# A recommendation tower on one core: paired Gram matmuls, copies by partition group, and a gather queue that no longer waits for TensorE

## The chip, the core and the metric

The kernel runs on one core of a Trainium2 chip. The metric is the device time of one launch in microseconds. Times in the text are in us unless another unit is written.

## What is computed

The batch has 2048 samples. For each one 26 embedding rows of 64 numbers are gathered from 26 tables. The steps that matter here, with shapes for the whole batch:

```
e = stack(tbl_f[ids[:, f]] for f in 26)                      # 2048 x 26 x 64, gathered
x = layer_norm(dense @ Wd.T)                                 # 2048 x 128
y = layer_norm(einsum('bnd,ed->bne', e, Ws))                 # norm over e = 128
y = layer_norm(einsum('bne,pn->bep', y, Wsi))                # norm over p = 32
T = concatenate([x, y transposed])                           # 2048 x 33 x 128
Z = einsum('bnd,bmd->bnm', T, T)                             # the 33 x 33 Gram matrix of each sample
z = layer_norm(Z[:, lower triangle] @ Wl.T)[:384 of 512]     # 528 pairs in
h = relu(concatenate([z, dense]) @ W_top1 + b_top1)          # 512
h = relu(h @ W_top2 + b_top2); out = h @ W_top3              # 256, then 1
```

Everything is in 32-bit floats.

## The kernel before

The batch is cut into 16 tiles of 128 samples. All engines run one hand-written software pipeline in steps of a quarter of a tile. A step is numbered h; there are 78 of them, and tile t passes stage S in step h = 4t + S. The constants at the top of the file (MEASURE 1, PROJECT 6, PAIRS 11 and so on) are these stages. In every step each engine walks through its own list of helpers in a fixed order, written out in the loop `for h in range(QUARTERS)` of its block. An engine executes its instructions in that order; semaphores are all that ties the engines together, and a wait at the head of one helper holds back every helper that stands behind it on that engine.

The steps repeat with period four. This text calls them by what runs in them beside the common work:
- **step A** (h = 1, 5, 9, ...): the batch of eight features, the layer norm after the interaction (`moments_o`, `recip_o`, `scale_o`, `interact_back`, `copy_z`), the first half of layer 1, and the last part of the shuffle;
- **step B** (h = 2, 6, ...): the transposes of the dense input, `copy_dt`, the first `normalize`, the second half of layer 1;
- **step C** (h = 3, 7, ...): the norm of the dense branch (`moments_x`, `recip_x`, `scale_x`), `by_sample`, `pair_rows`, `copy_zt`, layer 2;
- **step D** (h = 4, 8, ...): `dense_back`, `copy_x`, the second `normalize`, layer 3, `interact`, and the first part of the shuffle.

The common work of a step has three parts, which belong to three different quarters of tiles:
- **ab, measure**: GpSimd has gathered 6 or 8 features (L254, one indirect DMA for each feature). TensorE transposes them (L311), ScalarE copies them to SBUF (L487), TensorE multiplies them with a Gram matrix of the weights (`norms`, L320), and VectorE gets the variance from that (L742, L746). After every second batch `bound_n`, `deviation_n` and `normalize` (L762) scale the embeddings into `nrm`. `shuffle` (L770) transposes `nrm` in blocks of 32 x 32 into `byn`, so that features lie on partitions, four groups of 32.
- **bc, project**: for 32 samples `mix_features` (L329) mixes the features into `b_mix`, `copy_mixed` (L513, ScalarE) brings that to SBUF, `project` (L341) multiplies with the weights into `b_y`, `add_bias` (L775, VectorE) copies it out, `square_y` (L518, ScalarE), `variance` (L782, VectorE), `deviation_y` (L498, ScalarE) and `scale` (L787, L790, VectorE) normalize it into `V`.
- **cc, gram**: for the 32 samples of the step before, `gram` (L353) takes one 128 x 34 block of `V` for each sample (32 projected rows, the dense row `x`, and ones) and multiplies its first 32 columns with the whole block. Four samples stand side by side in column groups of 32. `copy_zs` (L524, ScalarE) copies the result of the 32 samples with one instruction of 128 x 272, and writes it with a stride of 32 elements.

Once per tile `by_sample` (L800, L803, L805) transposes the copied Gram matrices so that the samples lie along the free axis, and the rest of the network follows.

TensorE's list in a step is `dense_back`, `dense_transposes`, `mix_features`, `transposes`, `gram`, `project`, `interact_back`, `norms`, then the layers. VectorE's is `moments_o`, `moments_x`, `shuffle`, `by_sample`, `recip_o`, `recip_x`, `add_bias`, `norms`, `variance`, `normalize`, `by_sample`, `scale`, `shuffle`. ScalarE's is `copy_x`, `copy_mixed`, `copy_embt`, `deviation_x`, `deviation_o`, `copy_zs`, `scale_x`, `scale_o`, `copy_dt`, `copy_z`, `square_y`, `deviation_n`, `deviation_y`, then the copies of the layers. GpSimd gathers only. Before a batch it waits until the embeddings two tiles back are normalized, and, in the line below, until TensorE has done `norms` of the batch two before:

```
after(pool, nrm_ready, 2 * (t - 2) + b // 2 + 1)
after(pool, gw_done, 4 * t + b - 1)
```

There are seven PSUM tiles for all of this (`b_a`, `b_mix`, `b_y`, `b_z`, `b_x`, `b_l0`, `b_l1`), `b_y` with two banks.

## Time and profile before

| | us |
|---|---|
| median of 3 runs | 730.78 (727.78 to 732.14) |
| profiled execution | 729.7 |
| its span, first to last instruction | 727.9 |

| engine | busy, us | share of the span | instructions |
|---|---|---|---|
| TensorE matmul (PE) | 545.1 | 75% | 6955 |
| TensorE weight load (PEld) | 413.6 | 57% | 6955 |
| VectorE (DVE) | 522.9 | 72% | 769 |
| ScalarE (ACT) | 293.0 | 40% | 666 |
| GpSimd (POOL) | 443.5 | 61% | 422 |

The mean granted clock of TensorE is 0.923 of its full rate. A 32-bit matmul shows as two MATMUL records, so "x8" is four matmuls. Busy times count each moment once, so where instructions of an engine overlap, the next one starts before the sum of the durations. "Idle before" in square brackets is the time for which an engine had nothing running just before the row, and the name behind it is what the profile takes to have released it; "issue" there means that the profile shows no releaser. DMA_INDIRECT is the time GpSimd takes to write the descriptors of one gather, not the transfer.

### The profile page before, as it was taken

How to read it: one execution, taken by the hardware profiler on the slowest of the kernel's cores; microseconds unless marked ns; L12 is line 12 of the kernel's file. 1: busy time of each engine (PE TensorE's matmuls, PEld its weight loads, DVE VectorE, ACT ScalarE, POOL GpSimd, SP SyncE). 2: the span in 40 equal slices, each digit the busy share in tenths (PEclk: the TensorE clock that was granted, in tenths of full speed). 3: DMA queues.
4: the chain of work that ended last, by engine and by line, in shares of the span. 5: the costliest groups of instructions: out<-in, count | busy, mean ns of one | idle time of the engine just before them, and what ended most of it. 6: DMA issues, size and time to landing. Idle time of an engine off the chain costs nothing.

```text
span 727.9 us, 17269 instructions
## 1 busy us (share of the span) xinstructions
PE 545.1 (75%) x6955; PEld 413.6 (57%) x6955; DVE 522.9 (72%) x769; ACT 293.0 (40%) x666; POOL 443.5 (61%) x422
## 2 busy tenths in 40 slices
PE   1546676877887987778778878777788788777776
PEld 0445454655656675666556565655556476656465
DVE  2697886876777777778777777767777767776640
ACT  0412333344344445343444444443444444443431
POOL 6677777576776767676777767676767767620000
PEclk9999878999899999999998999999999989998999
DMA  7111111011111111111111111111111111100000
GB/s 206 37 24 33 21 33 26 15 32 24 30 23 28 25 30 25 28 23 22 30 25 28 23 29 25 31 23 27 23 22 30 25 21 24 23 9 2 1 2 0
DMA packets 22607, 20.20 MB, mean 28 GB/s; under 512 B 12016, under 2 KB 14720, under 8 KB 22528
## 3 DMA queue, kind: packets, MB, share of 16 engines
q0 software_dynamic: 13312, 13.66, 9.8%
q1 hardware_dynamic: 8400, 4.33, 2.2%
q8 instruction: 55, 0.90, 0.5%
q10 hardware_dynamic: 816, 1.11, 0.5%
q14 instruction: 24, 0.20, 0.1%
HBM read 19.07 MB, written 0.01 MB: 26 GB/s over the span
## 4 chain that ended last, share of the span: by engine, by line
PE 41%; DVE 25%; issue 23%; ACT 5%; SPq 1%; DMA 1%; POOL 1%; DVEq 0%; POOLq 0%
PE b_y L341 9%; PE b_l L412 8%; PE b_a L320 7%; PE b_z L353 5%; PE b_mix L329 5%; DVE byn L770 4%; DVE var_y L782 3%; DVE prod L742 3%; DVE V L790 2%; DVE yb L775 2%; PE b_a L311 2%; PE b_l L403 2%; DVE var_n L746 2%; SPq L207 1%; ACT sq L518 1%
## 5 line engine op out<-in xcount | busy, mean ns | idle before, releaser
L254 POOL DMA_INDIRECT emb<-in_tbl,idx x416 | 442.8, 1064 | 197.4 <-issue 118.6
L775 DVE TENSOR_TENSOR yb<-b_y,bias_y 128x1024 f32<-128x1024 f32 x64 | 78.1, 1220 | 107.2 <-PE b_y L341 107.2
L518 ACT ACTIVATE sq<-yb 128x1024 f32<-128x1024 f32 x64 | 67.5, 1055 | 82.9 <-DVE yb L775 82.9
L320 PEld LDWEIGHTS b_a<-gram_w,embt 128*128 128x128 f32 x416 | 71.1, 254 | 50.3 <-issue 45.6
L353 PE MATMUL b_z<-V 128*32 128x34 f32 x4096 | 52.5, 203 | 49.6 <-issue 34.0
L320 PE MATMUL b_a<-gram_w,embt 128*128 128x128 f32 x416 | 83.3, 355 | 3.8 <-ACT embt L487 3.8
L341 PE MATMUL b_y<-mixed,projw 64*128 64x512 f32 x256 | 83.9, 736 | 0.1
L782 DVE TENSOR_REDUCE var_y<-sq 128x32 f32<-128x1024 f32 x64 | 77.7, 1214 | 6.9 <-ACT sq L518 6.5
L353 PEld LDWEIGHTS b_z<-V 128*32 128x32 f32 x4096 | 45.4, 112 | 61.9 <-issue 43.0
L790 DVE TENSOR_TENSOR V<-yb,rstd_y 128x1024 f32<-128x1024 f32 x64 | 78.5, 1226 | 2.2
L329 PE MATMUL b_mix<-mix,byn 128*128 128x128 f32 x512 | 70.0, 281 | 4.0 <-DVE byn L770 4.0
L329 PEld LDWEIGHTS b_mix<-mix,byn 128*128 128x128 f32 x512 | 66.0, 198 | 11.9 <-issue 7.5
L396 PE MATMUL b_l<-wlt,zt 128*128 128x512 f32 x160 | 71.3, 592 | 0.0
L770 DVE STREAM_TRANSPOSE byn<-nrm 128x1024 f32<-128x1024 f32 x32 | 61.9, 1933 | 0.0
L742 DVE TENSOR_TENSOR prod<-b_a,emb 128x512 f32<-128x512 f32 (+1 forms) x64 | 37.5, 586 | 31.9 <-PE b_a L320 31.6
L513 ACT ACTIVATE mixed<-b_mix 128x512 f32<-128x512 f32 x64 | 38.1, 596 | 52.0 <-PE b_mix L329 50.7
L412 PE MATMUL b_l<-z_t,w 128*128 128x128 f32 x384 | 57.8, 290 | 0.0
L498 ACT ACTIVATE std_y<-var_y,eps 128x32 f32<-128x32 f32 x64 | 20.6, 321 | 88.2 <-DVE var_y L782 88.2
L412 PEld LDWEIGHTS b_l<-z_t,w 128*128 128x128 f32 x384 | 53.2, 209 | 0.0
L762 DVE TENSOR_TENSOR nrm<-emb,rstd_n 128x896 f32<-128x896 f32 (+1 forms) x32 | 51.3, 1603 | 1.1
L524 ACT ACTIVATE zs<-b_z 128x272 f32<-128x272 f32 x64 | 40.4, 632 | 23.3 <-PE b_z L353 22.8
L311 PE MATMUL b_a<-ident,emb 128*128 128x128 f32 x208 | 36.4, 292 | 17.5 <-DMA emb<-in_tbl,idx 17.1
(131 smaller groups left out, 695.3 us busy)
## 6 DMA issues: line engine op xcount, KB each, us to landing
emb<-in_tbl,idx POOLq DMA_INDIRECT x416, 2.5
dense<-in_r_dense_t SPq DMA_DIRECT2D x16, 128.0 KB
V<-in_L_rec_Wl ACTq DMA_DIRECT2D x1, 1056.0 KB, 5.2
w<-in_W_top SPq DMA_DIRECT2D x2, 512.0 KB, 6.4
w<-in_W_top SPq DMA_DIRECT2D x1, 768.0 KB, 5.2
out_y<-y_sb SPq DMA_DIRECT2D x16, 0.5 KB
idx<-in_ids SPq DMA_DIRECT2D x1, 195.0 KB, 5.1
wd<-in_L_rec_Wd SPq DMA_DIRECT2D x1, 128.0 KB
```

What stands on the lines that cost most here:

```text
L254: pool.indirect_dma_start(out=emb[t % 2][:, f, :], out_offset=None, in_=tables[f], in_offset=bass.IndirectOffsetOnAxis(ap=idx[:, t, f:f + ...
L320: last = nc.tensor.matmul(b_a[:, n * P:(n + 1) * P], embt[:, n, :], gram_w[:, :], start=True, stop=True)
L329: last = nc.tensor.matmul(b_mix[:, m * P:(m + 1) * P], byn[t % 2][:, j:j + 2, :].rearrange("p j d -> p (j d)"), mix[:, :], start=True, sto ...
L341: last = nc.tensor.matmul(b_y[:, j2, :], projw[r, :], mixed[c % 2][r, :], start=True, stop=True, tile_position=(64 * j2, 0))
L353: last = nc.tensor.matmul(b_z[32 * q:32 * q + 32, GRAM * j:GRAM * (j + 1)], v[:, 0:NP], v, start=True, stop=True)
L396: last = nc.tensor.matmul(b_l1[:, :], zt[:, c, :], wlt[:, c, :], start=(c == 0), stop=(c == RC - 1))
L412: last = nc.tensor.matmul(dst, w1[:, c, m * P:(m + 1) * P], rhs, start=(n == 0), stop=(n == 4))
L518: nc.scalar.activation(sq[:, :, :, :], yb[c % 2][:, :, :, :], ACT.Square, scale=NP ** -0.5).then_inc(y_squared, 1)
L770: nc.vector.transpose(byn[t % 2][:, :, d].rearrange("p j d -> p d j"), nrm[:, d, :]).then_inc(byn_ready, 1)
L775: nc.vector.tensor_tensor(yb[c % 2][:, :, :, :].rearrange("e h s p -> e (h s) p"), b_y[:, :, :].rearrange("e h (s p) -> e (h s) p", p=NP), ...
L782: nc.vector.tensor_reduce(var_y[c % 2][:, :], sq[:, :, :, :].rearrange("e h s p -> e (h s) p"), AXX, ALU.add).then_inc(vary_done, 1)
L790: nc.vector.tensor_tensor(V[t % 2][:, :, c, :, :, 0:NP].rearrange("e h m q p -> e h (m q) p"), yb[c % 2][:, :, :, :], rstd_y[c % 2][:, :]. ...
```

## The change

Samples are grammed in pairs. `V` is laid out anew, so that two samples lie in one stretch of 68 columns: the `x` and ones of the first, the 64 projected columns of both, the `x` and ones of the second. One matmul takes the middle 64 columns as weights and streams all 68. Its result holds two wanted blocks on the diagonal and two crossed ones that nobody reads. A quarter's 32 samples are now 16 matmuls instead of 32. Because the result needs twice the room, `gram` is called twice: its first half writes `b_z`, its second half writes `b_mix`, and so it has to wait until `copy_mixed` has emptied that bank.

`copy_zs` is called twice as well. Each call copies the diagonal blocks with four instructions, one for each group of 32 partitions, 32 x 136 elements each. `zs` has two more slots, cleared once at the start. `copy_x` writes the dense column of `V` with four instructions instead of one. `by_sample`'s last transpose takes 128 x 128 elements instead of 128 x 64, and `pair_rows` takes two accumulating matmuls for it instead of one transpose. `shuffle` is cut into four parts instead of two.

The order changes on three engines. On TensorE `mix_features` moves behind the first half of `gram`, and `norms` moves in front of its second half. On VectorE `norms` and `bound_n` come before `add_bias`, and `variance` comes behind `normalize` and `by_sample`. On ScalarE `copy_embt` comes before `copy_mixed`, and `square_y` behind `deviation_n`. GpSimd's wait for `gw_done` is gone.

```
-                    after(pool, gw_done, 4 * t + b - 1)
...
             def mix_features(t, c):
                 if c == 0:
-                    pe.wait_ge(byn_ready, 2 * (t + 1))
+                    pe.wait_ge(byn_ready, 4 * (t + 1))
                 after(pe, mixed_copied, 4 * t + c)
+                after(pe, zs_copied, 2 * (4 * t + c - 1))
...
-            def gram(t, c):
+            def gram(t, c, k):
                 if c == 0:
                     pe.wait_ge(x_copied, 2 * (t + 1))
                 pe.wait_ge(y_scaled, 4 * t + c + 1)
-                after(pe, zs_copied, 4 * t + c)
-                for j in range(8):
-                    for q in range(NQ):
-                        v = V[t % 2][:, j % 2, c, j // 2, q, :]
-                        last = nc.tensor.matmul(b_z[32 * q:32 * q + 32, GRAM * j:GRAM * (j + 1)], v[:, 0:NP], v, start=True, stop=True)
+                if k == 0:
+                    after(pe, zs_copied, 2 * (4 * t + c) - 1)
+                else:
+                    pe.wait_ge(mixed_copied, min(4 * t + c + 2, 4 * T))
+                for j in range(4):
+                    for q in range(2):
+                        v = V[t % 2][:, c, j % 2, 2 * k + j // 2, q, :]
+                        last = nc.tensor.matmul([b_z, b_mix][k][64 * q:64 * q + 64, PAIRED * j:PAIRED * (j + 1)], v[:, 2:2 + 2 * NP], v,
+                                                start=True, stop=True, tile_position=(0, 64 * q))
...
-                nc.tensor.transpose(b_x[0:64, 0:P], zb[:, ZB_X:ZB_X + 2 * NP], ident[:, :], tile_position=(0, 0))
+                for k in range(2):
+                    nc.tensor.matmul(b_x[0:64, 0:P], zb[:, ZB_X + 64 * k:ZB_X + 64 * (k + 1)], ident[:, :], start=(k == 0), stop=(k == 1),
+                                     tile_position=(0, 0))
...
+                if ab:
+                    transposes(*ab)
+                if cc:
+                    gram(*cc, 0)
                 if bc:
                     mix_features(*bc)
                 if ab:
-                    transposes(*ab)
+                    norms(*ab)
                 if cc:
-                    gram(*cc)
+                    gram(*cc, 1)
                 if bc:
                     project(*bc)
                 if (t := tile(h, INTERACT_NORM)) is not None:
                     interact_back(t)
-                if ab:
-                    norms(*ab)
...
-            def copy_zs(t, c):
-                act.wait_ge(gram_done, 4 * t + c + 1)
-                if c == 0:
+            def copy_zs(t, c, k):
+                act.wait_ge(gram_done, 2 * (4 * t + c) + k + 1)
+                if c == 0 and k == 0:
                     after(act, zb_ready, 3 * (t - 1))
-                nc.scalar.activation(zs[t % 2][:, :, 8 * c:8 * c + 8].rearrange("p c j -> p j c"),
-                                     b_z[:, 0:8 * GRAM].rearrange("p (j c) -> p j c", c=GRAM), ACT.Copy).then_inc(zs_copied, 1)
+                for q in range(NQ):
+                    r, slot = slice(32 * q, 32 * q + 32), 2 * (q % 2)
+                    first = GRAM * (q % 2)
+                    last = nc.scalar.activation(
+                        zs[t % 2][r, slot:slot + GRAM, 8 * c + 4 * k:8 * c + 4 * k + 4].rearrange("p c j -> p j c"),
+                        [b_z, b_mix][k][r, 0:4 * PAIRED].rearrange("p (j c) -> p j c", c=PAIRED)[:, :, first:first + GRAM], ACT.Copy)
+                last.then_inc(zs_copied, 1)
...
+                for q in range(NQ):
+                    last = nc.scalar.activation(V[t % 2][:, :, :, :, q // 2, 2 * (NP + 1) * (q % 2)].rearrange("e c h m -> e c m h"),
+                                                src[:, 32 * q:32 * q + 32].rearrange("e (c m h) -> e c m h", m=4, h=2),
+                                                ACT.Identity, scale=gd[:, 0:1], bias=bd[:, 0:1])
+                last.then_inc(x_copied, 1)
```

The loops of ScalarE and VectorE after the change, in the order in which a step runs them:

```
ScalarE: copy_x, copy_embt, copy_mixed, deviation_x, deviation_o, copy_zs(0), scale_x, scale_o, copy_zs(1),
         copy_dt, copy_z, deviation_n, square_y, deviation_y, relu2, copy_zt, copy_y, relu1
VectorE: moments_o, moments_x, shuffle(2), by_sample(0), recip_o, recip_x, norms, bound_n, add_bias,
         normalize, shuffle(3), by_sample(1), variance, scale, shuffle(0), shuffle(1)
```

## Rows read from the trace of the kernel before

**Rows 1.** One tile's period by engine: stretch, length, busy time and count, clock, DMA:
```profile
299.90:340.60 40.70, 32.32 (x432) 24.48 (x431) 30.29 (x41) 17.71 (x39) 27.66 (x26) 0.92 0.13 26
```

**Rows 2.** Waits of the whole run: waiting engine and line, releaser, total, times, longest:
```profile
DVE yb L775 <- PE b_y L341: 107.2, 48, 5.5
...
POOL emb L254 <- PE b_a L320: 77.1, 26, 5.2
```

**Rows 3.** VectorE in order of time, the writes of V: start, duration, what, idle before:
```profile
305.42 1.23 DVE L790 TENSOR_TENSOR V<-yb,rstd_y 128x1024 f32<-128x1024 f32 x1
...
314.43 1.23 DVE L790 TENSOR_TENSOR V<-yb,rstd_y 128x1024 f32<-128x1024 f32 x1
...
323.60 1.23 DVE L790 TENSOR_TENSOR V<-yb,rstd_y 128x1024 f32<-128x1024 f32 x1
...
333.79 1.23 DVE L790 TENSOR_TENSOR V<-yb,rstd_y 128x1024 f32<-128x1024 f32 x1
...
346.10 1.23 DVE L790 TENSOR_TENSOR V<-yb,rstd_y 128x1024 f32<-128x1024 f32 x1
```

**Rows 4.** TensorE in order of time, step B:
```profile
304.58 1.06 PE L329 MATMUL b_mix<-mix,byn 128*128 128x128 f32 x8
305.47 0.49 PE L311 MATMUL b_a<-ident,emb 128*128 128x128 f32 x3
306.70 0.89 PE L353 MATMUL b_z<-V 128*32 128x34 f32 x64 [0.74 <-DVE V L790]
307.53 1.13 PE L341 MATMUL b_y<-mixed,projw 64*128 64x512 f32 x4
308.59 0.94 PE L320 MATMUL b_a<-gram_w,embt 128*128 128x128 f32 x6
```

**Rows 5.** VectorE in order of time, step B, between its two writes of V:
```profile
308.70 1.22 DVE L775 TENSOR_TENSOR yb<-b_y,bias_y 128x1024 f32<-128x1024 f32 x1 [2.05 <-PE b_y L341]
309.84 0.55 DVE L742 TENSOR_TENSOR prod<-b_a,emb 128x384 f32<-128x384 f32 x1
...
311.09 1.21 DVE L782 TENSOR_REDUCE var_y<-sq 128x32 f32<-128x1024 f32 x1
...
312.49 1.73 DVE L762 TENSOR_TENSOR nrm<-emb,rstd_n 128x896 f32<-128x896 f32 x1
```

**Rows 6.** ScalarE in order of time, steps A and B:
```profile
304.68 0.32 ACT L498 ACTIVATE std_y<-var_y,eps 128x32 f32<-128x32 f32 x1 [2.85 <-DVE var_y L782]
304.90 0.61 ACT L571 ACTIVATE h<-b_l,b1p 128x128 f32<-128x128 f32 x2
305.67 0.60 ACT L513 ACTIVATE mixed<-b_mix 128x512 f32<-128x512 f32 x1 [0.16 <-PE b_mix L329]
...
307.63 0.65 ACT L524 ACTIVATE zs<-b_z 128x272 f32<-128x272 f32 x1 [0.98 <-PE b_z L353]
308.07 0.41 ACT L530 ACTIVATE dt<-b_x 128x256 f32<-128x256 f32 x1
309.96 1.06 ACT L518 ACTIVATE sq<-yb 128x1024 f32<-128x1024 f32 x1 [1.47 <-DVE yb L775]
```

**Rows 7.** TensorE in order of time, start of step C:
```profile
315.76 0.97 PE L353 MATMUL b_z<-V 128*32 128x34 f32 x64 [2.33 <-issue]
316.66 2.08 PE L341 MATMUL b_y<-mixed,projw 64*128 64x512 f32 x4
```

**Rows 8.** The same start of step C: stretch, length, busy, clock, DMA:
```profile
315.80:318.80 3.00, 3.00 (x69) 0.54 0.13 27
```

**Rows 9.** VectorE in order of time, step A:
```profile
334.94 2.00 DVE L770 STREAM_TRANSPOSE byn<-nrm 128x1024 f32<-128x1024 f32 x1
...
339.33 1.21 DVE L775 TENSOR_TENSOR yb<-b_y,bias_y 128x1024 f32<-128x1024 f32 x1
```

**Rows 10.** TensorE in order of time: a start-up wait for gathers, and the last gram:
```profile
92.85 1.11 PE L311 MATMUL b_a<-ident,emb 128*128 128x128 f32 x4 [5.29 <-DMA emb<-in_tbl,idx]
...
700.00 0.77 PE L353 MATMUL b_z<-V 128*32 128x34 f32 x64 [2.00 <-DVE V L790]
```

More of the change, by code:

```diff
@@ L600, in _ @@
                     scale_o(t)
+                if cc:
+                    copy_zs(*cc, 1)
                 if (t := tile(h, DENSE)) is not None:
@@ L666, in prepare @@
                 nc.vector.memset(w3p[:, :, :], 0.0)
-                nc.vector.memset(V[0][:, :, :, :, :, NP + 1], 1.0)
+                nc.vector.memset(V[0][:, :, :, :, :, 1:PAIRED:2 * (NP + 1)].rearrange("e a b c d x -> e (a b c d) x"), 1.0)
+                for z_sb in zs:
+                    for q in range(NQ):
+                        slot = GRAM * (1 - q % 2)
+                        nc.vector.memset(z_sb[32 * q:32 * q + 32, slot:slot + 2, :], 0.0)
             def prepare_mlp():
@@ L857, in _ @@
                 if bc:
-                    variance(*bc)
+                    add_bias(*bc)
                 if ab and ab[1] % 2:
                     normalize(ab[0], ab[1] // 2)
+                if (t := tile(h, SHUFFLE)) is not None:
+                    shuffle(t, 3)
                 if (t := tile(h, PAIRS)) is not None:
@@ L864, in _ @@
                 if bc:
+                    variance(*bc)
                     scale(*bc)
@@ L867, in _ @@
                     shuffle(t, 0)
+                    shuffle(t, 1)
                 if h == 1:
```

47 lines of the change are left out of this document (22 added, 25 removed).

## The prediction, made before the changed kernel was run

> **What bounds the kernel now.** I read the stretches by engine first. In one tile of 40.7 us VectorE is busy for 30.3, TensorE for 32.3 and ScalarE for 17.7 [rows 1]. Nobody is full, so the time is a loop of waits and not the work of one engine. The waits say which loop: the longest is that of VectorE's `add_bias` for `project` [rows 2]. The writes of `V` show the length of each step. From one to the next are 9.01, 9.17, 10.19 and 12.31 us, for B, C, D and A, in sum 40.68 per tile [rows 3]. The loop of one step is: `V` is written, `gram` and `project` run on TensorE, `add_bias`, the square on ScalarE, `variance`, the root, `scale`, `V` again. In step B `V` is ready at 306.65, `project` ends at 308.66 [rows 4], and from `add_bias` (308.70) to the end of the next `V` (315.66) are 6.96 us [rows 3, 5]. So 2.05 us of the 9.01 belong to TensorE, and VectorE idles through them [rows 5]. `mix_features` and `transposes` cost nothing here: they run before `V` is ready (304.58 to 305.96, [rows 4]).
>
> GpSimd stalls for 77 us on TensorE's norms [rows 2], but a stall costs only if somebody waits for the gathers. I found such waits only in the first 101 us, the largest of them that counts at 92.85 [rows 10]; after that no transpose waits for a gather.
>
> **The change, step by step.** I set `V` ready = 0 and walk one step of each kind.
>
> *TensorE's block.* `mix_features` and `norms` now stand behind the first half of `gram`, that is, behind the wait for `V`. In step B:
> - First half of `gram`: 16 records instead of 64, each twice as long, and two column groups instead of four. The whole `gram` took 0.83 to `project`'s start [rows 4], that is 64 records in four groups, so 16 in a row of about 45 to 50 ns each. Now 8 stand in a row for each half. If a record costs the same as before, a half takes 0.35; if it doubles with the columns, 0.7; if the column groups no longer overlap, 1.3. I take 0.55, between the first two, because load and stream share the record and the next larger row, 128 columns in 111 ns (0.89 for 8), grows more slowly than the columns do.
> - `mix_features`: 0.89 to the next start, 1.06 to its end [rows 4]. It ends at 0.05 + 0.55 + 1.06 = 1.65.
> - `copy_mixed`: 0.60 [rows 6], ends at 2.3. `norms` (0.94, [rows 4]) lies beside it. The second half of `gram` waits for `copy_mixed`, so it runs from 2.35 to 2.9.
> - `project`: 1.06 [rows 4], ends at 4.0.
>
> The block is 4.0 where it was 2.05. What VectorE gets for it: `norms` on VectorE (309.84 to 311.09, 1.25 us, [rows 5]) now lies inside the block instead of behind `add_bias`.
>
> *ScalarE's copies.* Each half of `copy_zs` is four instructions. Nothing in the trace is a 32-partition copy of 136 elements. From below: the root of 32 elements lets the next one start after 0.22. From above: the whole 128 x 272 copy lets the next start after 0.44 [rows 6]. I take 0.35, because the strided copy is dearer than its size: 0.65 long for 272 elements against 0.60 for 512 unstrided [rows 6]. So a half is 1.4 (0.9 to 1.8), 2.8 in a step instead of 0.44. It hides behind `project` and `add_bias` only as far as these reach.
>
> The Trainium skill (ScalarE: Activation LUTs, What ACT_TABLE_LOAD costs) gives a copy with immediate scale 186 ns plus 0.833 ns per element, with 93 ns overlap. By that a piece would let the next start after about 0.21 us, an estimate, and ScalarE would never be late. For the 512-element copy the trace agrees (613 ns by the page, 0.60 measured); for the strided one it does not (413 ns by the page, 0.65 measured). So I stay with the trace, and the page's number is the condition of the first rival below.
>
> *Step B after the block.* `add_bias` 4.03 to 5.26, next start at 5.15. `normalize` comes next and waits for `deviation_n`, which stands behind both copies and `copy_dt`: the first copy starts at 2.2, both end at 5.0, `copy_dt` adds 0.35, `deviation_n` 0.3: 5.65. Then reciprocal and `nrm` (0.27 + 1.6, [rows 5]) to 7.5; the square (1.06) lies beside them. From `variance`'s start to the end of `V`: 1.21, then root to V's start 0.74 (304.68 to 305.42), then 1.23, [rows 3, 5, 6], with the semaphores 3.2. `V` ends at 10.7. Before: 9.0. **B: +1.65.**
>
> *Step C.* TensorE is done with its lists at about 7.0 of step B and then idles 3.6 us until `V` at 10.7. After the 2.33 us gap before C it started at the lower level: a granted clock of 0.54, `project` 2.08 where it takes 1.13 [rows 4, 7, 8]. So I expect about 3 us at 1.2 GHz again, now with more work in them. The block becomes 5.25. `by_sample` (behind `add_bias` now) lies beside the square. On ScalarE `deviation_x` and `scale_x` stand between the copies: the copies end at 6.65, the square at 7.7, `V` at 10.9. Before: 9.17. **C: +1.75.** The lower clock is about 1.0 of it: it holds up `copy_mixed` and with it both copies.
>
> *Step D.* `dense_back` and the transposes end 0.35 after `V`, since `copy_zt` comes late in C; the four pieces of `copy_x` and `copy_embt` come before `copy_mixed`. The block ends at 4.5; `normalize` is shorter than B's by 0.2 and there is no `copy_dt`. `V` at 10.5 where it was 10.19. **D: +0.3.** The gap before D is about 2.2 us; I take it that the clock stays up.
>
> *Step A.* Before, `add_bias` started 4.3 us after `V` (335.02 to 339.33), behind two half shuffles of 2.0 and the moments [rows 3, 9], and then VectorE waited for `norms`, which stood behind `interact_back` on TensorE. Now two quarter shuffles, the moments and one quarter shuffle take 3.55, `norms` (eight features) 1.4, `add_bias` starts at 4.95, and the other quarter shuffle lies beside the square. ScalarE: `deviation_o` at 3.0, copies and `scale_o` to 6.25, `copy_z` to 6.65, square to 7.7, `V` at 10.9 instead of 12.31. **A: -1.4.** This is the one real gain.
>
> Sum per tile: 1.65 + 1.75 + 0.3 - 1.4 = +2.3 us.
>
> *The rest.* 58 steps measure (h = 7 to 64), 14.5 tiles: 14.5 x 2.3 = +33.4. Of the last steps, four have no `norms` and no `normalize`; their block grows just as much and VectorE gains nothing: 4 x 1.75 = +7. Start: without its wait GpSimd would have the batch awaited at 92.85 several us earlier; the next thing there is `V` (92.1), so -1.8 [rows 10]. End: `by_sample` of the last tile gets its input about 2.5 us later, but behind the last `gram` (700.00, [rows 10]) TensorE has layer work for most of it: +0.7. The clearing of `zs`, the one more accumulating matmul and the larger last transpose are 0.1 to 0.3 each in idle stretches: 0. If the matmul had no cover it would cost 0.1 per tile.
>
> Together +39. On the profiled execution's 729.7 that is **769**; this execution lies 1 us under the median of 730.8.
>
> GpSimd's missing wait gives nothing in the middle: it runs ahead until it is held by `nrm_ready` two tiles back, and its stall changes its name.
>
> The Trainium skill (TensorEngine Tiling (Array Packing), Key Properties) says that a change of tiling mode drains TensorE. Before, a step goes from full array to 32-column groups to 64-row groups and back, three changes; now there are five. `norms` right behind `project` takes 0.94 for 6 records where 8 of `mix_features` take 1.06 [rows 4], so a drain of about 0.1 is in the rows. Two more of these would make +0.2 for each step, an estimate, about 10 us in all; it is in my range, not in the sum.
>
> **Rivals.**
> - *The pieces are cheap (no change).* A copy piece at 0.23 and a half of `gram` at 0.35. The block is 3.5, ScalarE is never late: B 9.75, C 10.2, D 9.9, A 10.45, sum 40.3, -0.4 per tile; with start and end about 727. For it: the short root. Against it: the strided row.
> - *VectorE's filled idle decides (faster).* Moving `norms` (1.25 to 1.4) out of VectorE's path gains up to 5.3 per tile. The place is the wait for `project`; it decides if the block grows by less than 1.3. That needs the cheap pieces and the full clock in C as well, 1.2 less: sum 39.1, -1.6 x 14.5 = -23, with start and end about 707. Against it: `mix_features` and the copy of its result alone are 1.5 us that nothing can shorten.
> - *ScalarE becomes the loop (slower still).* A piece at 0.44 puts the square 0.7 to 0.9 later in each step, and D falls to the lower clock (+1.1): sum 46, +5.3 x 14.5 and the ends: about 812.
> - *GpSimd's wait was on the path all along.* Then the 77 us of its stalls, 4.8 per tile, come off. Against it: there is no wait for a gather after the start. The block would hold the step at its new length anyway; I give it nothing of its own.
>
> **How the numbers follow.** Forecast 0.62, with its own range 750 to 790 (a piece 0.29 to 0.40, clock up or down in D). ScalarE as the loop 0.20, cheap pieces 0.08, the faster case 0.10. The range that leaves two in ten out runs from 738, between forecast and cheap pieces, to 800, with half of the ScalarE case in it. Within 0.5% is about what a measurement of this kernel can't tell from no change: slower by more 0.82, within 0.07, faster by more 0.11.
>
> **What would show it.** Right: `project` ends about 4 us after `V` in B; `mix_features` starts only after the first half of `gram`; steps B and C near 10.8, A under 11; `copy_zs` pieces 0.3 to 0.4 apart; low clock at the start of C. Wrong: VectorE's wait for `project` shorter than before; pieces about 0.2 apart; A well under 10; or `transposes` that no longer lie before `V`.

## The result: 14% slower, and what the profile after shows

The changed kernel takes **833.64** (median of 10 runs, 826.59 to 854.53) where the kernel before takes 728.52 (726.29 to 732.35, 10 runs beside it). The ratio is 1.139 with a 95% interval of 1.134 to 1.144. The profiled execution took 834.42, its span 832.6, at a mean granted clock of 0.92. The ratio leaves out four of the thirteen executions on record, which took 839 to 855 at a granted clock of 0.85 to 0.90, so the changed kernel's part in it is lower than the median above (828.7). By the ratio the loss is 101, and the losses and gains below are worked out from the ratios in the same way. I had forecast 769 and a range up to 800: the direction and the two main causes were right, the size was not. +39 was forecast, +101 came.

The stretch of one tile by engine in the changed kernel, columns as in [rows 1]:

```profile
365.98:412.50 46.52, 37.59 (x305) 28.84 (x305) 31.05 (x43) 27.94 (x70) 24.82 (x26) 0.89 0.11 22
```

A tile takes 46.5 where it took 40.7. VectorE's work is the same (31.05, 30.29 before), ScalarE's went from 17.71 to 27.94. Again no engine is full. The waits of the changed kernel:

```profile
POOL emb L256 <- DVE nrm L786: 131.2, 20, 8.1
...
DVE prod L766 <- PE b_a L322: 101.8, 45, 4.8
...
DVE yb L799 <- PE b_y L344: 44.3, 51, 4.9
```

The second wait of VectorE for TensorE in the kernel before, beside the 107.2 of `add_bias` [rows 2]:

```profile
DVE prod L742 <- PE b_a L320: 31.6, 22, 2.3
```

VectorE now waits in front of the norms, since these stand first in its list: 101.8 + 44.3 = 146.1 for TensorE, where the two waits were 107.2 + 31.6 = 138.8. That alone is only 7 more. VectorE's waits put down to ScalarE grew from about 18 to about 97; the largest are 29.1 for the deviation of the dense branch, 24.8 for the root of `variance` (7.4 before), 22.8 for the square (6.5 before) and 13.6 for the root of `normalize`. They are not all ScalarE's own time: the 29.1 are waits in step C behind `copy_mixed`, which waits for TensorE's longer block. GpSimd's stall has a new name and is longer. The lengths of the steps, from one write of `V` to the next, in VectorE's timeline:

```profile
366.05 1.23 DVE L815 TENSOR_TENSOR V<-yb,rstd_y 128x1024 f32<-128x1024 f32 x1
...
378.63 1.23 DVE L815 TENSOR_TENSOR V<-yb,rstd_y 128x1024 f32<-128x1024 f32 x1
...
389.95 1.23 DVE L815 TENSOR_TENSOR V<-yb,rstd_y 128x1024 f32<-128x1024 f32 x1
...
401.66 1.23 DVE L815 TENSOR_TENSOR V<-yb,rstd_y 128x1024 f32<-128x1024 f32 x1
...
413.07 1.23 DVE L815 TENSOR_TENSOR V<-yb,rstd_y 128x1024 f32<-128x1024 f32 x1
```

That is D 12.6, A 11.3, B 11.7, C 11.4. Medians over the steps h = 20 to 59, ten of each kind, worked out from all such rows of both traces:

| step | before | after | change | forecast |
|---|---|---|---|---|
| A | 12.26 | 11.31 | -0.95 | -1.4 |
| B | 8.99 | 11.50 | +2.51 | +1.65 |
| C | 9.09 | 11.43 | +2.34 | +1.75 |
| D | 10.20 | 12.30 | +2.10 | +0.3 |
| tile | 40.54 | 46.54 | +6.00 | +2.3 |

The median of D hides two kinds of tile: four of the ten take 11.1, the others 12.1 to 12.6. The means, which add up to the time, are 12.14 to 11.31 for A (-0.8), 8.99 to 11.52 for B (+2.5), 8.89 to 11.43 for C (+2.5) and 10.20 to 11.93 for D (+1.7).

From the first write of `V` to the one of step 19 the change is 130.7 to 153.6, from there to step 59 402.3 to 461.9, and for the next ten steps, the last, 92.6 to 111.4. Together +101 of the +105 between the two profiled executions, so the loss lies in the loop from its first tile to its last.

**Step B on TensorE**, to be read against [rows 4]; `V` ended at 391.18:

```profile
391.63 0.69 PE L360 MATMUL b_z<-V 128*64 128x68 f32 x16
392.26 1.16 PE L332 MATMUL b_mix<-mix,byn 128*128 128x128 f32 x8
393.25 0.83 PE L322 MATMUL b_a<-gram_w,embt 128*128 128x128 f32 x6
394.19 0.69 PE L360 MATMUL b_mix<-V 128*64 128x68 f32 x16
394.82 1.13 PE L344 MATMUL b_y<-mixed,projw 64*128 64x512 f32 x4
```

The order is the one forecast. The block is 4.77 where I had 4.0. TensorE comes 0.45 late to the first half, because layer 1 of step A was still running; a half `gram` takes 0.63 to the next start (0.55 forecast). **ScalarE and VectorE in the same step**, against [rows 5, 6]:

```profile
393.95 1.62 ACT L539 ACTIVATE zs<-b_z 32x136 f32<-32x136 f32 x4
395.59 1.64 ACT L539 ACTIVATE zs<-b_mix 32x136 f32<-32x136 f32 x4
397.25 0.38 ACT L547 ACTIVATE dt<-b_x 128x256 f32<-128x256 f32 x1
...
397.73 1.05 ACT L530 ACTIVATE sq<-yb 128x1024 f32<-128x1024 f32 x1
```
```profile
396.00 1.23 DVE L799 TENSOR_TENSOR yb<-b_y,bias_y 128x1024 f32<-128x1024 f32 x1 [0.52 <-PE b_y L344]
397.86 0.24 DVE L783 RECIPROCAL rstd_n<-std_n 128x14 f32<-128x14 f32 x1 [0.64 <-ACT std_n L505]
```

Eight pieces take 3.30, from 393.95 to 397.25: 0.41 from one to the next, where I took 0.35 out of 0.22 to 0.44. A piece is 0.40 long, so no piece overlaps the one before it, while the root and the whole copy of [rows 6] let the next instruction start 0.1 to 0.2 before their end. `add_bias` ended at 397.23, and only 0.5 later can the square start, with `normalize` waiting 0.64 for the root behind the copies.

**Step D on TensorE** is the step with the largest miss; `V` ended at 367.28. Below it the clock of the same stretch (busy times as in [rows 1], then the granted clock, 0.62):

```profile
367.06 0.45 PE L384 MATMUL b_x<-ident,xn 128*128 128x128 f32 x1 [1.42 <-ACT zt L574]
367.30 0.85 PE L313 MATMUL b_a<-ident,emb 128*128 128x128 f32 x3
368.08 1.18 PE L360 MATMUL b_z<-V 128*64 128x68 f32 x16
369.18 1.70 PE L332 MATMUL b_mix<-mix,byn 128*128 128x128 f32 x8
...
372.28 1.13 PE L344 MATMUL b_y<-mixed,projw 64*128 64x512 f32 x4
```
```profile
367.30:371.30 4.00, 4.00 (x34) 3.54 (x33) 0.00 (x0) 2.29 (x7) 2.67 (x3) 0.62 0.13 26
```

The block is 6.13 long (4.5 forecast). `dense_back` and the transposes push the first half 0.80 behind `V` (0.35 forecast), and then a half `gram` takes 1.10 to the next start instead of 0.63: TensorE runs most of the block at its lower level, 1.2 GHz. I had assumed that the clock stays up in D. In the next tile it does; there `V` ended at 414.30:

```profile
414.65 0.69 PE L360 MATMUL b_z<-V 128*64 128x68 f32 x16
...
417.87 1.13 PE L344 MATMUL b_y<-mixed,projw 64*128 64x512 f32 x4
```
```profile
414.30:418.30 4.00, 4.00 (x52) 3.31 (x53) 0.91 (x2) 3.70 (x11) 2.69 (x3) 1.00 0.13 25
```

Here the first half starts 0.35 behind `V`, as forecast, and the block is 4.70. The granted clock of the first 4 us after each `V`, in the ten tiles of the table, separates the two kinds: 1.00 in the four short steps D, 0.61 to 0.68 in the six long ones. TensorE's idle time just before is the same in both (1.42 and 1.41 before `dense_back`), so that wait alone doesn't decide it. Step C has 0.59 to 0.70 in all ten tiles. The kernel before pays too: its D has 1.00 always, its C 0.57 to 0.65 in eight tiles of 8.9 to 9.3, and 1.00 in the two that take 8.0.

### The profile page after: what moved, and what is told of

Same layout as the page of the kernel before. It is cut to its first block, busy times and chain, and to the rows that moved or that the text cites. A ratio compares the mean times of both kernels' runs of the same rounds, so it can differ in the third digit from the quotient of the medians.

```text
span 832.6 us, 13887 instructions
## 1 busy us (share of the span) xinstructions
PE 615.8 (74%) x4955; PEld 467.3 (56%) x4955; DVE 541.1 (65%) x809; ACT 463.8 (56%) x1162; POOL 414.2 (50%) x422
## 4 chain that ended last, share of the span: by engine, by line
PE 39%; DVE 22%; ACT 19%; issue 18%; SPq 1%; DMA 1%; DVEq 0%; ACTq 0%
ACT zs L539 10%; PE b_mix L332 9%; PE b_l L422 8%; DVE var_y L806 6%; PE b_z L360 5%; PE b_y L344 5%; PE b_a L322 4%; DVE byn L794 4%; PE b_mix L360 3%; ACT sq L530 3%; DVE V L815 2%; DVE yb L799 2%; PE b_a L313 2%; DVE rstd_y L811 1%; SPq L211 1%
## 5 line engine op out<-in xcount | busy, mean ns | idle before, releaser
L256 POOL DMA_INDIRECT emb<-in_tbl,idx x416 | 413.6, 994 | 253.5 <-DVE nrm L786 131.2
L360 PE MATMUL b_z<-V 128*64 128x68 f32 x1024 | 51.3, 250 | 102.4 <-issue 55.4
L360 PEld LDWEIGHTS b_z<-V 128*64 128x64 f32 x1024 | 41.8, 156 | 118.0 <-issue 66.1
L799 DVE TENSOR_TENSOR yb<-b_y,bias_y 128x1024 f32<-128x1024 f32 x64 | 78.2, 1223 | 44.3 <-PE b_y L344 44.3
L539 ACT ACTIVATE zs<-b_mix 32x136 f32<-32x136 f32 x256 | 102.2, 399 | 3.7 <-PE b_mix L360 0.6
L766 DVE TENSOR_TENSOR prod<-b_a,emb 128x512 f32<-128x512 f32 (+1 forms) x64 | 37.6, 587 | 101.9 <-PE b_a L322 101.8
L539 ACT ACTIVATE zs<-b_z 32x136 f32<-32x136 f32 x256 | 101.0, 395 | 4.0 <-PE b_z L360 1.8
L332 PE MATMUL b_mix<-mix,byn 128*128 128x128 f32 x512 | 92.9, 337 | 0.7 <-DVE byn L794 0.7
L806 DVE TENSOR_REDUCE var_y<-sq 128x32 f32<-128x1024 f32 x64 | 77.4, 1209 | 23.2 <-ACT sq L530 22.8
L332 PEld LDWEIGHTS b_mix<-mix,byn 128*128 128x128 f32 x512 | 78.5, 234 | 6.5 <-DVE byn L794 1.1
L794 DVE STREAM_TRANSPOSE byn<-nrm 128x512 f32<-128x512 f32 x64 | 65.3, 1057 | 0.0
L422 PE MATMUL b_l<-dt,w 128*128 128x128 f32 x256 | 47.1, 312 | 23.3 <-ACT z_t L584 23.3
L422 PEld LDWEIGHTS b_l<-dt,w 128*128 128x128 f32 x256 | 37.8, 212 | 37.8 <-ACT z_t L584 27.1
```

What stands on the lines that cost most here:

```text
L256: pool.indirect_dma_start(out=emb[t % 2][:, f, :], out_offset=None, in_=tables[f], in_offset=bass.IndirectOffsetOnAxis(ap=idx[:, t, f:f + ...
L332: last = nc.tensor.matmul(b_mix[:, m * P:(m + 1) * P], byn[t % 2][:, j:j + 2, :].rearrange("p j d -> p (j d)"), mix[:, :], start=True, sto ...
L360: last = nc.tensor.matmul([b_z, b_mix][k][64 * q:64 * q + 64, PAIRED * j:PAIRED * (j + 1)], v[:, 2:2 + 2 * NP], v, start=True, stop=True, ...
L422: last = nc.tensor.matmul(dst, w1[:, c, m * P:(m + 1) * P], rhs, start=(n == 0), stop=(n == 4))
L539: last = nc.scalar.activation(zs[t % 2][r, slot:slot + GRAM, 8 * c + 4 * k:8 * c + 4 * k + 4].rearrange("p c j -> p j c"), [b_z, b_mix][k] ...
L794: nc.vector.transpose(byn[t % 2][:, :, d].rearrange("p j d -> p d j"), nrm[:, d, :]).then_inc(byn_ready, 1)
```

## The experiments

Every kernel stands against the kernel before, run beside it on the same chip. "Tile" is the sum of the median lengths of the four steps.

### GpSimd's wait alone

Kernel `b_free_gathers`: the kernel before without its wait for TensorE's norms.

```
-                    after(pool, gw_done, 4 * t + b - 1)
```

> The kernel before with one edit: GpSimd's wait for TensorE's norms is gone. If the wait never bound the steady steps: 725 to 729, a gain of at most 2 us from the start. If gathers paced the kernel: under 715.

728.82, ratio 0.999 (0.997 to 1.001). The wait cost nothing. The same inside the changed kernel, where the wait is put back:

```
+                    after(pool, gw_done, 4 * t + b - 1)
```

> The changed kernel with GpSimd's wait for TensorE's norms put back, all else as changed. Theory: the third part of the change is worth nothing in the changed kernel either, since a tile takes 46.5 and GpSimd needs about 34 of them: 830 to 838. Rival: inside the longer steps the wait would cost again, since the norms stand earlier but the steps end later: 840 or more. A time under 828 would say that gathers running ahead disturb the loop.

829.6, ratio 1.137 (1.133 to 1.141); the changed kernel had 1.139. GpSimd stalls on the norms for 162.2 in this kernel and for 131.2 on `nrm` in the changed one, and the time is the same. All of the +101 lies in the instructions and the order.

### Order alone and instructions alone

`b_new_order` has the instructions of the kernel before (one `gram` of 64, one `copy_zs`, one `copy_x`) in the order of the changed one on all three engines, shuffle quarters included:

```
TensorE: ... transposes, gram, mix_features, norms, project ...
ScalarE: copy_x, copy_embt, copy_mixed, ..., copy_zs, ..., deviation_n, square_y, deviation_y ...
```

> The kernel before with its own gram (one call, 32 matmuls) and its one copy, but with the changed order of helpers on TensorE, ScalarE and VectorE (and the shuffle in quarters). Theory 1, the order lengthens TensorE's block behind the wait for V: the block is gram 0.8, mix_features 1.06, its copy 0.6, project 1.06, so 3.6 instead of 2.05; VectorE gets norms back; 745 to 770. Theory 2, the cost lies in the split copies alone: 720 to 735.

793.85, ratio 1.090 (1.084 to 1.096), tile 43.5, more than either theory gave. `a_old_order` is the opposite, the instructions of the change in the old order (with the shuffle in halves):

```
-                    gram(*cc, 0)
...
+                    mix_features(*bc)
+                    transposes(*ab)
+                    gram(*cc, 0)
+                    gram(*cc, 1)
+                    project(*bc)
+                    interact_back(t)
+                    norms(*ab)
```

> The changed kernel's instructions (paired gram in two halves, eight copy pieces, four pieces of copy_x) in the order of the kernel before on TensorE, ScalarE and VectorE. Theory 1 (order): most of the loss is gone, 745 to 770. Theory 2 (split instructions): most of it stays, 785 or more.

802.11, ratio 1.098 (1.094 to 1.101), tile 44.4. So the order alone costs 66, the instructions alone 71, and both together 101 and not 137: they hide behind each other. The block of step B in `b_new_order`, on TensorE, in a tile with the longer of two kinds of B (11.5; the others take 10.1):

```profile
369.91 0.80 PE L353 MATMUL b_z<-V 128*32 128x34 f32 x64 [1.98 <-DVE V L789]
370.64 1.43 PE L329 MATMUL b_mix<-mix,byn 128*128 128x128 f32 x8
371.86 1.49 PE L320 MATMUL b_a<-gram_w,embt 128*128 128x128 f32 x6
373.28 1.86 PE L341 MATMUL b_y<-mixed,projw 64*128 64x512 f32 x4
```

`V` ended at 369.86 and `project` at 375.14: 5.3 where it was 2.05, without a single new instruction. `mix_features` and `norms` stand between `gram` and `project`, behind a wait that they don't need (`mix_features` used to run before it, `norms` behind `project`), and the wait of 1.98 in front is followed by slower matmuls: 1.43 for `mix_features` and 1.86 for `project`, where 1.06 and 1.13 stood [rows 4].

### The copies

`a_one_copy` copies each half of `gram` with one instruction of 128 x 136 (it leaves out the choice of the diagonal block):

```
-                for q in range(NQ):
-                    r, slot = slice(32 * q, 32 * q + 32), 2 * (q % 2)
-                    ...
+                last = nc.scalar.activation(zs[t % 2][:, 0:GRAM, 8 * c + 4 * k:8 * c + 4 * k + 4]...,
+                                            [b_z, b_mix][k][:, 0:4 * PAIRED]...[:, :, 0:GRAM], ACT.Copy)
```

> The changed kernel, but each half of the Gram result is copied by one instruction of 128 x 136 instead of four of 32 x 136. It leaves out the choice of the diagonal block by partition group, so the pairs of every second sample group hold other numbers. Theory 1 (order): ScalarE was late only in steps A, B and D, by 1.15, 0.64 and 0.37 us of VectorE's waiting in the changed kernel's trace, so about 2.2 per tile come off: 795 to 805. Theory 2 (the copies set the pace): the 2.6 us per step come off where they were on the path: 770 or less.

805.18, ratio 1.103 (1.097 to 1.109): 27 come back. The groups of `copy_zs`, first in the changed kernel, then in this one (count, busy time, mean ns of one, idle before):

```profile
L539 ACT ACTIVATE zs<-b_mix 32x136 f32<-32x136 f32 x256 | 102.2, 399 | 3.7 <-PE b_mix L360 0.6
...
L539 ACT ACTIVATE zs<-b_z 32x136 f32<-32x136 f32 x256 | 101.0, 395 | 4.0 <-PE b_z L360 1.8
```
```profile
L536 ACT ACTIVATE zs<-b_mix 128x136 f32<-128x136 f32 x64 | 25.9, 405 | 35.9 <-PE b_mix L360 34.4 <-issue 0.6
L536 ACT ACTIVATE zs<-b_z 128x136 f32<-128x136 f32 x64 | 25.4, 396 | 2.4 <-PE b_z L360 2.4
```

A copy of 32 partitions costs what a copy of 128 costs, 0.40. Cut by partition groups the work is four times as dear. The same cut made in the kernel before, `b_split_copy`:

```
-                nc.scalar.activation(zs[t % 2][:, :, 8 * c:8 * c + 8]..., b_z[:, 0:8 * GRAM]..., ACT.Copy)
+                for k in range(2):
+                    for q in range(NQ):
+                        r = slice(32 * q, 32 * q + 32)
+                        last = nc.scalar.activation(zs[t % 2][r, :, 8 * c + 4 * k:8 * c + 4 * k + 4]...,
+                                                    b_z[r, 4 * k * GRAM:4 * (k + 1) * GRAM]..., ACT.Copy)
```

> The kernel before with one edit: its single copy of the Gram result, 128 x 272, is made by eight instructions of 32 x 136, same elements and same places. If the copies explain the cost of the new instructions in the old order (+73): 780 to 800. If they only hurt together with the paired gram: 730 to 750.

811.94, ratio 1.111 (1.108 to 1.113), or +81, again more than forecast. Eight pieces instead of one take the kernel before four fifths of the way to the changed one. Step A of it, on ScalarE, TensorE and VectorE:

```profile
367.60 3.21 ACT L527 ACTIVATE zs<-b_z 32x136 f32<-32x136 f32 x8
370.83 0.58 ACT L564 ACTIVATE z<-b_l,r_o 128x384 f32<-128x384 f32 x1
...
371.47 0.70 PE L403 MATMUL b_l<-ident,z 128*128 128x128 f32 x3 [4.79 <-ACT z L564]
...
373.92 0.69 DVE L746 TENSOR_TENSOR prod<-b_a,emb 128x512 f32<-128x512 f32 x1 [3.66 <-PE b_a L320]
```

`scale_o` stands behind the pieces on ScalarE, `interact_back` waits for it on TensorE, `norms` stand behind that, and VectorE waits 3.66 for the norms. So the price of the pieces is that of what stands behind them: 81 here, 27 in the changed kernel against one copy for each half, where `norms` no longer stand behind `interact_back`, and 13 in the old order with halves (`a_old_order_one_copy` below).

### The block

`a_mix_early` is the changed kernel with `mix_features` ahead of the wait for `V` again:

```
+                    mix_features(*bc)
                     transposes(*ab)
                     gram(*cc, 0)
-                    mix_features(*bc)
                     norms(*ab)
```

> The changed kernel with mix_features back in front of transposes, that is, in front of the wait for V; everything else as changed. Theory 1: the block loses mix_features and the copy behind it (about 1.6 us per step), but then the copies on ScalarE, 3.3 us per step, hold up square_y; about 3 us per tile come off: 780 to 795. Theory 2: no change, 825 to 835.

787.83, ratio 1.077 (1.070 to 1.084): 45 come back. With both, the early mixing and the single copies:

> The changed kernel with both edits: one copy per half, and mix_features in front of the wait for V. Leaves out the choice of the diagonal block. If the two costs hide behind each other (TensorE's block covers the copies), both together give back more than the sum of the two alone: 735 to 750. If they add: the sum of the two gains.

749.56, ratio 1.027 (1.024 to 1.030), tile 40.9. 82 of the 101 are back, more than 27 + 45 = 72: each of the two had covered a part of the other. What is left, 20, was not taken apart; the second half of `gram` behind `copy_mixed` and the rest of the order are the candidates. The old order with single copies, `a_old_order_one_copy` (the two diffs above together):

> The changed kernel's instructions in the old order, with one copy of 128 x 136 per half of the Gram result instead of four. It leaves out the choice of the diagonal block. What is left of the change is the paired gram in two halves and copy_x in four pieces. If the copies are what made the instructions dear (802 against 729): 730 to 742. If the paired gram is: 780 or more.

790.05, ratio 1.080 (1.078 to 1.083). Here 13 come back for the copies against 27 in the new order, and +59 stays with one copy per half and the old order. Step D in its trace; `V` ended at 390.89:

```profile
391.48 0.30 PE L384 MATMUL b_x<-ident,xn 128*128 128x128 f32 x1 [0.45 <-ACT zt L570]
391.62 1.12 PE L332 MATMUL b_mix<-mix,byn 128*128 128x128 f32 x8
...
393.98 0.69 PE L360 MATMUL b_mix<-V 128*64 128x68 f32 x16 [0.30 <-ACT mixed L524]
...
395.78 1.23 DVE L794 TENSOR_TENSOR yb<-b_y,bias_y 128x1024 f32<-128x1024 f32 x1 [4.89 <-PE b_y L344]
```

`dense_back` at the head of TensorE's list holds up `mix_features`; the four pieces of `copy_x` (1.21) stand in front of `copy_mixed` on ScalarE, and the second half of `gram` waits for that. Which part of the +59 is this chain's and which the halves', I did not separate.

### The clock

`a_warm` computes the second half of layer 1 twice, to shorten TensorE's idle time before step C:

```
-                for m in (2 * k, 2 * k + 1):
+                for m in (2 * k, 2 * k + 1) * (1 + k):
```

> The changed kernel, but the second half of layer 1 is computed twice (step B, 2.2 us of TensorE work more in a gap of 3.8 us before step C). If the low clock at the start of C and D is a real part of the loss (about 1.3 us of block in each): 810 to 822. If the clock does not matter there: 830 to 836.

832.0, ratio 1.142 (1.138 to 1.147): no gain. C fell from 11.43 to 10.48, with a granted clock of 1.00 after every `V`, but D is now long in all ten tiles (mean 12.65, clock 0.50 to 0.67) where six were: the low stretch had moved to the next gap. `a_filled` fills both gaps with matmuls whose results nobody reads, three at the end of step B and one at the end of step C:

```
+            def filler(t, c, n):
+                pe.wait_ge(y_biased, 4 * t + c + 1)
+                for _ in range(n):
+                    nc.tensor.matmul(b_y[:, 0, :], ident[:, :], w1[:, 3, :], start=True, stop=True)
...
+                if bc and bc[1] == 0:
+                    filler(*bc, 3)
...
+                if bc and bc[1] == 1:
+                    filler(*bc, 1)
```

> The changed kernel with filler matmuls whose result nobody reads, in TensorE's two long gaps: three of 128 x 512 at the end of step B, one at the end of step C behind pair_rows. The computation is whole. If the lower clock is a real part of the loss: step C 10.5 instead of 11.4 and all D steps at 11.1 instead of every second one at 12.5, so about 1.6 us per tile, 805 to 815. If, as in the run with layer 1 doubled, the low stretch only moves to another step: 826 to 834.

806.41, ratio 1.103 (1.099 to 1.107), tile 44.4, mean granted clock 0.956 instead of 0.92. TensorE did more work and the kernel gained 26. C is 10.48 and D 11.14 in every tile. Its step D and then its step C; the write of `V` ended at 356.83 and 390.84:

```profile
354.68 1.13 PE L403 MATMUL b_y<-w,ident 128*128 128x512 f32 x2
...
357.24 0.69 PE L360 MATMUL b_z<-V 128*64 128x68 f32 x16
...
386.59 2.74 PE L403 MATMUL b_y<-w,ident 128*128 128x512 f32 x6
...
390.93 0.69 PE L360 MATMUL b_z<-V 128*64 128x68 f32 x16 [1.27 <-issue]
```

The half `gram` is at 0.69 in both, where D above had 1.18, and the granted clock after `V` is 1.00 in C and D of all ten tiles. So the lower level costs the changed kernel at least 26, and filling the gaps in front of the two blocks gives that back. Not all of it belongs to the change, because the kernel before pays for its own low steps C: 8.89 in the mean where 8.0 was possible. From the step lengths I estimate 1.7 per tile for the changed kernel and 0.9 for the one before, which leaves about 13 of the 101 to the clock. No run filled the gaps of the kernel before.

### A better order

`b_norms_early` keeps the old instructions and puts `mix_features`, `transposes` and `norms` ahead of `gram`, with VectorE's new list:

```
TensorE: ... mix_features, transposes, norms, gram, project, interact_back ...
ScalarE: copy_x, copy_mixed, copy_embt, ..., deviation_n, square_y, deviation_y ...
```

> The kernel before with one part of the new order: norms stands in front of gram on TensorE (with mix_features and transposes, so all three run before V is ready), and VectorE has the new order, norms before add_bias. Gathers wait as before. Theory 1: the block stays at 2.05 and VectorE's 1.25 us of norms leave its path in all four steps: 670 to 700. If VectorE's norms only changes places with its wait for project, or TensorE's lists come too late: 715 to 730.

713.48, ratio 0.977 (0.974 to 0.980). VectorE's part of the change, together with the early `norms`, is a gain of 17 if the block stays short. In its step D (one of the longer ones: most take 10.6, some 12.8) `mix_features` and the norms still stood behind `dense_back`:

```profile
359.56 0.30 PE L376 MATMUL b_x<-ident,xn 128*128 128x128 f32 x1 [1.82 <-ACT zt L554]
...
363.58 1.14 PE L353 MATMUL b_z<-V 128*32 128x34 f32 x64
```

`V` was ready at 359.91, 3.7 before `gram` could start. `b_norms_early_back_late` moves this too:

```
-                    dense_back(t)
...
                     project(*bc)
+                    dense_back(t)
...
-                    copy_x(t)
...
                     copy_zs(*cc)
+                    copy_x(t)
```

> The kernel with norms in front of gram (713), and in addition dense_back and copy_x of step D moved behind project and copy_zs. In step D TensorE waited 1.8 us for copy_zt before dense_back, with mix_features, transposes and norms queued behind it; V was ready at 359.91 and gram started only at 363.58. If that wait is on the path, D falls from 10.6 to about 8.5 and the whole to 678 to 690. If another wait takes its place: 705 to 714.

698.18, ratio 0.956 (0.953 to 0.959), less of a gain than forecast. The same move in the changed kernel:

> The changed kernel with dense_back behind project on TensorE and copy_x behind the second copy_zs on ScalarE (step D only). In step D of the changed kernel mix_features, norms and both halves of gram stand behind dense_back, which waits for copy_zt: V is ready at 367.28, gram starts at 368.08 with the low clock, and the block takes 6.1 us instead of the 4.5 forecast. If this is the term that the forecast missed: D 11 or less in every tile, in sum 1.0 to 2.5 per tile less, 800 to 820. If D is long for another reason: 828 to 838.

849.08, ratio 1.168 (1.163 to 1.173), which is 21 slower than the change and the opposite of what I expected. `copy_x` now stands behind eight pieces and in front of the root; ScalarE, step D:

```profile
378.22 1.64 ACT L539 ACTIVATE zs<-b_mix 32x136 f32<-32x136 f32 x4
379.88 1.21 ACT L563 ACTIVATE V<-b_x,bd,gd 128x32 f32<-128x32 f32 x4
...
381.28 0.32 ACT L505 ACTIVATE std_n<-var_m,eps 128x12 f32<-128x12 f32 x1
```

D is now 12.2 in every tile at a granted clock of 1.00, 1.1 more than the short D of the changed kernel at the same clock. C takes 12.3 (median) instead of 11.43, at a clock of 0.50 to 0.61 instead of 0.59 to 0.70. Why the low stretch grows there stays open.

`a_best_order` gives the changed instructions that whole order (the TensorE list of `b_norms_early`, with both halves of `gram` in the place of the one, and the move above):

> The changed kernel's instructions (paired gram, eight copy pieces) in the best order found: mix_features, transposes and norms in front of both halves of gram, dense_back and copy_x late in step D; VectorE as changed. The same order with the old instructions took 698. If the eight pieces (3.3 us per step on ScalarE) stay hidden behind project and add_bias: 705 to 725. If they set the pace as in the old order: 755 to 785.

811.95, ratio 1.112 (1.111 to 1.114), far above both theories. With the old instructions nearly the same order takes 698 (there ScalarE has `copy_mixed` before `copy_embt`, and GpSimd has its wait), so the instructions alone cost about 114 in it. Again ScalarE's queue of pieces ends in a wait of VectorE:

```profile
369.07 0.23 DVE L781 RECIPROCAL rstd_n<-std_n 128x12 f32<-128x12 f32 x1 [2.31 <-ACT std_n L503]
```

In the fast kernel `norms` still waited 0.7 to 1.9 per step for `copy_embt`. `b_embt_first` gives that copy the first place:

```
TensorE: ... transposes, mix_features, norms, gram, project, dense_back ...
ScalarE: copy_embt, copy_mixed, ...
```

> The 698 kernel, but TensorE transposes the embeddings before mix_features and ScalarE copies them (copy_embt) before copy_mixed. norms waited 0.74, 0.74, 1.93 and 1.17 us for copy_embt in steps A, B, C and D. Where V was ready before norms ended (C: V at 381.64, gram at 382.96; D: V at 391.21, gram at 392.49) 0.5 us each come off: 685 to 693. If copy_mixed, now second, holds up project instead: 697 or more.

**671.5**, ratio 0.921 (0.918 to 0.924), tile 35.5: the fastest kernel of the study together with the next one, with the instructions of the kernel before (the shuffle in quarters) and 8% under it. Part of that is the clock: in the ten tiles of the middle it is 1.00 after every `V` in C and D, and C takes 7.9 where it took 8.89 in the mean. What holds the kernel is new, the longest wait of TensorE:

```profile
PE b_a L311 <- DMA emb<-in_tbl,idx: 55.8, 37, 7.6
```

The gathers are late: over most of the run the transposes of a batch start about 1.5 after GpSimd has written the descriptors of its last gather. `b_embt_first_free` therefore takes GpSimd's wait away here as well:

```
-                    after(pool, gw_done, 4 * t + b - 1)
```

> The kernel b_embt_first without GpSimd's wait for TensorE's norms. In b_embt_first a tile takes 35.5, and in 355 to 390 GpSimd issues 26 gathers in 35.0 with 0.30 between one and the next and almost no stall; its waits for the norms are 12.6 in the whole run, where the kernel before had 77. Theory 1 (descriptor writing is the bound now): the wait hides nothing in the middle, only its stalls at the start come off: 662 to 670. Theory 2 (the wait has become the bound of the short loop): a tile falls by 0.5 or more, 650 to 661. Theory 3 (still worth nothing, as in b_free_gathers): 670 to 673.

671.69, ratio 0.921 (0.918 to 0.924): nothing in the time, but not because the gathers still hold the loop. GpSimd's waits in this trace are, but for 1.9 at the start, only the time between two gathers, and TensorE has no wait for a gather left:

```profile
POOL emb L253 <- issue: 126.5, 415, 0.3
```
```profile
PE b_a L319 <- ACT embt L486: 41.8, 42, 2.9
```

GpSimd writes descriptors without a pause from 3.4 to 584.9, 1.40 for each of the 416 gathers, 36.3 for a tile's 26. Without its stalls at the start it gets up to 16.8 ahead of the transposes, and is still 6.7 ahead at the end. So the bound changed and the time did not: with the wait the loop is held by the gathers (35.6 per tile in the mean), without it by other waits (36.0 per tile), the longest of TensorE's being that of `norms` for `copy_embt`; GpSimd has 12% of the chain that ended last with the wait and no share in it without. The two bounds lie so close that neither run shows what a kernel without both would take. Nor is 36.3 a floor: a gather takes 1.24 from one to the next at best and up to 2.7 at worst.

## Why the prediction was wrong

**Bound of the kernel before: right.** A loop of waits, in which what stands between `V` and `add_bias` counts. `b_new_order` (+66 with no new work in the block) and `b_embt_first` (-58 by order) show it.

**Where the miss lies.** +39 was forecast and +105 came between the two profiled executions. Of the 65 that I missed, about 37 are in the ten tiles of the table (6.0 per tile for 2.3), 15 in the first 13 steps, 9 in the last ten and 5 before the first and after the last `V`. I did not look into the steps at the start. By the means, the 3.7 per tile are 1.4 in D, 0.9 in B, 0.8 in C and 0.6 in A.

**Step D: the assumption that failed.** "I take it that the clock stays up" was wrong in six tiles of ten. I had +0.3 for D; +1.7 was measured in the mean, +0.9 where the clock stayed up and +2.3 where it fell. So the clock in D is 0.8 of the 3.7. "The transposes end 0.35 after `V`" holds where the clock is up (414.65 behind 414.30). In C I had the low clock in the sum, at about 1.0, and 0.95 came back when it was filled away (11.43 to 10.48): right.

**The copies: the mis-sized term that counts most.** 0.41 for 0.35, within my bounds, at 8 pieces a step: 0.5 in each of the steps A, B and D, where the square stands behind them, or by my estimate 1.5 of the 3.7. I priced the piece by its elements between a root and a whole copy. The whole copy, 0.44 for twice the elements, was the nearer row, and I had no row that said a quarter of the partitions makes it cheaper. The square in A starts 1.05 after `add_bias` has ended (385.83 to 386.88), behind the pieces and `z_t`; with one copy for each half A is 10.31 and D 10.58. The Trainium skill (ScalarE: Activation LUTs, What ACT_TABLE_LOAD costs) gives, by 186 ns + 0.833 per element, 299 ns for 136 elements, an estimate; 395 to 399 ns were measured. The measurement decides. The page's sum is for tiles of 128 partitions and has no term for their number; by the traces it needs none, 396 to 405 ns on 128 against 395 to 399 ns on 32.

**TensorE's block: right in order, short in size.** B 4.77 for 4.0, C 5.78 for 5.25 (402.89 to 408.67), D 4.70 or 6.13 for 4.5. In B half of the 0.77 is the late start. A half `gram` at 0.63 for 0.55 is close. In C another 0.3 of the miss is my row: I read 9.17 for the step before, and its mean is 8.89.

**The rival that came near.** ScalarE as the loop (piece 0.44, low clock in D, sum 46, 812, chance 0.20) has both terms that I had mis-sized, and the measured mean is 46.2 per tile. That the sum fits so well is partly luck: the piece measured 0.41 and the clock was low in six steps D of ten. Even this rival stood 22 under the time, 7 of it in the middle and the rest at the start and the end.

**Adding instead of coupling.** I took the block and the copies each with a fixed price. The runs show that they share cover: -27 for the copies, -45 for `mix_features`, -82 for both. The prices hold only at the point where they were read.

**GpSimd's wait: right.** 0.999 (0.997 to 1.001) before, no difference inside the change, and none in the fastest kernel, though there another wait took its place.

**The other rivals.** Cheap pieces: refuted by 395 to 399 ns. VectorE's filled idle: its mechanism exists (`b_norms_early` gains 17 with it) but not behind this block. The mode change of TensorE's tiling was not separated by any run; in step B `mix_features` takes 0.99 to the next start behind half a `gram` (392.26 to 393.25) and 0.89 in [rows 4], which fits my 0.1 and doesn't prove it.

## What to carry to other kernels

In a pipeline that is a loop of waits, nothing should stand between the loop's wait and its next link that does not need the wait: putting two helpers there cost 66; putting `norms` in front of the wait and `dense_back` and `copy_x` behind the link, with VectorE's and ScalarE's lists to match, gained 58. Price an instruction that is cut by partition groups at the price of the whole one, and put the pieces behind everything on that engine for which another engine waits. Look at the granted clock behind the idle time that a longer step leaves on TensorE, tile by tile and in both kernels: a median can hide that every second step pays. When a bound is removed and the time stays, look whether another bound was waiting at the same length.

## What was not expected of the hardware

- ScalarE's strided copy takes 395 to 405 ns for 136 elements on 32 or on 128 partitions, and the next one starts 0.41 after the last when four stand in a row, without overlap.
- Pairing halves the matmuls and makes `gram` longer: two halves of 16 records take 2 x 0.63 = 1.26 to the next start, the 64 records of the whole `gram` took 0.83 [rows 4].
- Added matmuls made a kernel faster by 26 (`a_filled`), and filling one gap of the two made it no faster (`a_warm`), because the low stretch moved to the next gap.
- The same step, behind the same idle time of 1.4, had its block at 1.00 of the clock in one tile and at 0.62 in the next.
- One indirect gather of 128 rows occupies GpSimd for 1.24 to the next one at best and for 1.40 in the mean of `b_embt_first_free`, so 26 of them take 36 there.
